# A mixture of experts unrolled and software-pipelined over its iterations, with the token buffer turned time-major

### Which function is being tuned?

```python
h = tok(x)                                   # 64 images -> (64, 256, 64)
# state space: a linear scan over the tokens, then
x = y @ W_C.T + b_C + (u @ W_D.T + b_D)      # forcing: u @ W_B.T + b_B
x = gelu(x); out = x * sigmoid(x) + u
h = layernorm(h + out)
# mixture
shared = relu(relu(h @ sW1 + sb1) @ sW2 + sb2) @ sW3 + sb3
all_out = [relu(relu(h @ eW1[e] + eb1[e]) @ eW2[e] + eb2[e]) @ eW3[e] + eb3[e] for e in range(4)]
topv, topi = top_k(softmax(h @ gW + gb), 2)
h = layernorm(h + shared + sum(softmax(topv) * all_out[topi]))
```

### What does the change do?

The columns of `hT` go from (sequence, image, token) order to time-major: 16 steps of the scan's chunk, each a run of 512 columns (256 for each half). VectorE's `tokens` scatters its 256 columns accordingly; `drive`, `direct` and the residual sums read runs of 256 columns; an iteration of the mixture takes two steps of one half, and the host puts the output back in order. The output of an iteration leaves in one transfer.

The mixture is written out as a Python loop over 18 rounds. In round i TensorE does the first and second layers of iteration i, the spreading and the third layers of iteration i - 1, and the output rows of iteration i - 2; the logits and the variance stay one ahead, and the centring is now one ahead. The ring has four banks and 19 uses an iteration; the sum of the third layers has a bank of its own (`bank_sum`), and the turned routing goes to `bank_base`. Of the ReLUs, VectorE has five instead of three: the second half of each expert's first layer and one of the shared second layer. `h2` has three buffers and `h2s` two.

```diff
         def tokens_at(h, n, steps):
-            return hT[:, h * HP:(h + 1) * HP].rearrange("p (n j) -> p j n", j=L)[:, n * steps:(n + 1) * steps]
+            return hT[:, :].rearrange("p (j n) -> p j n", j=L)[:, n * steps:(n + 1) * steps, h * HS:(h + 1) * HS]
+        def tokens_in(i):
+            return tokens_at(i // N_PIECE, i % N_PIECE, 2)
         def tokens_of(g):
-            return slice((g // 2) * HW + g % 2, (g // 2 + 1) * HW, 2)
+            return slice((g % 2) * HS + (g // 2) * P, (g % 2) * HS + (g // 2 + 1) * P)
-        mix_ring = banks[0:3] + banks[6:8]
+        bank_sum = banks[7]
+        mix_ring = banks[0:3] + banks[6:7]
...
             def store(i, p):
                 sp.wait_ge(out_ready, i + 1)
-                for a in range(2):
-                    for m in range(2):
-                        sp.dma_start(t["out"][2 * i + a, m].rearrange("(k f) c -> k f c", f=2),
-                                     out_t[:, p, a].rearrange("p (f m c) -> p f m c", f=2, m=2)[:, :, m]
-                                     ).then_inc(stored[p], 16)
+                sp.dma_start(t["out"][i], out_t[:, p].rearrange("p a n -> p (a n)")).then_inc(stored[p], 16)
...
             # TensorE
-                pe.matmul(bank_cen[:, :], centre, chunk(hT[:, :], i), start=True, stop=True).then_inc(centred_mm, 1)
+                pe.matmul(bank_cen[:, :], centre, tokens_in(i), start=True, stop=True).then_inc(centred_mm, 1)
...
+            def experts_first(i):
+                for e in range(E):
+                    pair = [claim("expert1", i, e, m) for m in range(2)]
+                    for m in range(2):
+                        rows = slice(C * m, C * m + C)
+                        pe.matmul(pair[m][:, :], ew1[rows, e, :], h2[rows, i % 3, :], start=True, stop=True).then_inc(ring_mm, 1)
+            def spread_routes(i):
+                pe.wait_ge(routing_low, i + 1)
+                for n in range(4):
+                    pe.matmul(claim("spread", i, n)[:, :], exact[0:N_ROUTE, H_SEL + n * P:H_SEL + (n + 1) * P],
+                              route[0:N_ROUTE, :], start=True, stop=True).then_inc(ring_mm, 1)
+                pe.wait_ge(sum_taken, i)
...

...
-            mixture(pe, mstep)
-            out_rows(ITERS - 1)
+            for i in range(ITERS + 2):
+                live, ahead, late = i < ITERS, i + 1 < ITERS, 1 <= i <= ITERS
+                if live:
+                    shared_first(i)
+                if ahead:
+                    centre_rows(i + 1)
+                if live:
+                    turn_logits(i)
+                if i >= 2:
+                    out_rows(i - 2)
+                if live:
+                    experts_first(i)
+                    shared_second(i)
+                if late:
+                    spread_routes(i - 1)
+                if ahead:
+                    variance(i + 1)
+                if live:
+                    experts_second(i)
+                if late:
+                    third_layers(i - 1)
+                if ahead:
+                    logits(i + 1)
+                if live:
+                    turn_routing(i)
...
             # VectorE
             def tokens(u, m):
-                dst = hT[:, :].rearrange("p (u b n) -> p u b n", b=2, n=PT)[:, u]
-                dve.scalar_tensor_tensor(dst, qp[:, :, 3 * PT:4 * PT], bqkv[:, 2:3],
-                                         means[:, m, 0, :].rearrange("p (b n) -> p b n", b=2),
+                dst = hT[:, :].rearrange("p (j u b n) -> p u b n j", j=L, b=2, n=NCK // 2)[:, u]
+                dve.scalar_tensor_tensor(dst, qp[:, :, 3 * PT:4 * PT].rearrange("p b (n j) -> p b n j", j=L), bqkv[:, 2:3],
+                                         means[:, m, 0, :].rearrange("p (b n j) -> p b n j", b=2, j=L),
                                          ALU.add, ALU.add).then_inc(tokens_ready, 1)
...
-            mixture(dve, mstep)
-            square_sum(ITERS - 1)
-            finish(ITERS - 1, (ITERS - 1) % 2)
+            for i in range(ITERS + 2):
+                live, ahead, late, behind = i < ITERS, i + 1 < ITERS, 1 <= i <= ITERS, i >= 2
+                if live:
+                    routing(i)
+                    gates(i)
+                    for e in range(E):
+                        relu_expert1(dve, i, e, 1)
+                    relu_shared2(dve, i, 1)
+                if behind:
+                    square_sum(i - 2)
+                if late:
+                    for n in range(4):
+                        weigh(i - 1, n)
+                if behind:
+                    finish(i - 2, i % 2)
+                if live:
+                    ranks(i)
+                    chosen(i)
+                if ahead:
+                    normed(i + 1)
+                if late:
+                    total(i - 1)
+                if live:
+                    route_low(i)
```

More of the change, by code:

```diff
@@ L68 @@
 N_PIECE = HP // CH
-STORE = 4 * 16
+STORE = 16
 VALUE_ORDER = (0, 2, 1, 3)
@@ L281, in build @@
         ring_mm = sem("ring_mm")
-        taken = [sem(f"taken{r}") for r in range(5)]
+        taken = [sem(f"taken{r}") for r in range(4)]
+        sum_mm = sem("sum_mm")
+        sum_taken = sem("sum_taken")
         weights_rounded = sem("weights_rounded")
@@ L322, in cut @@
             return a
-        h2 = cut(2 * CH).rearrange("p (i n) -> p i n", i=2)
+        h2 = cut(3 * CH).rearrange("p (i n) -> p i n", i=3)
         sq3 = cut(CH)
@@ new lines, in book @@
+        def book(*use):
+            slots[use] = len(slots)
+        for i in range(ITERS + 1):
+            if i < ITERS:
+                book("shared1", i)
+                for e in range(E):
+                    for m in range(2):
+                        book("expert1", i, e, m)
+                for m in range(2):
+                    book("shared2", i, m)
+            if i >= 1:
+                for n in range(4):
+                    book("spread", i - 1, n)
+            if i < ITERS:
+                for n in range(4):
+                    book("expert2", i, n)
@@ L397, in relu, with bank_of, wait_made, wait_taken @@
+        def bank_of(*use):
+            return mix_ring[slots[use] % RING]
+        def wait_made(eng, *use):
+            eng.wait_ge(ring_mm, slots[use] + 1)
+        def wait_taken(eng, *use):
+            eng.wait_ge(taken[slots[use] % RING], slots[use] // RING + 1)
+        def relu(eng, dst, bias, *use):
+            wait_made(eng, *use)
+            bank, done = bank_of(*use), taken[slots[use] % RING]
+            if eng is nc.vector:
                 eng.tensor_scalar(dst, bank[:, :], bias, 0.0, ALU.add, ALU.max).then_inc(done, 1)
@@ L399, in relu, with relu_shared1, relu_expert1, relu_shared2 @@
                 eng.activation(dst, bank[:, :], ACT.Relu, bias=bias).then_inc(done, 1)
+        def relu_shared1(eng, i):
+            if i >= 1:
+                wait_made(eng, "shared2", i - 1, 1)
+            relu(eng, h1s, ebias[:, 6:7], "shared1", i)
+        def relu_expert1(eng, i, e, m):
+            if i >= 1:
+                wait_made(eng, "expert2", i - 1, 2 * (e // 2) + m)
+            relu(eng, h1e[:, m, e], ebias[:, e:e + 1], "expert1", i, e, m)
+        def relu_shared2(eng, i, m):
+            if i >= 2:
+                eng.wait_ge(sum_mm, i - 1)
+            relu(eng, h2s[:, i % 2, m], ebias[:, 7:8], "shared2", i, m)
+        def relu_expert2(eng, i, n):
+            if i >= 1:
+                wait_taken(eng, "spread", i - 1, n)
+            relu(eng, h2e[:, n % 2, n // 2], ebias[:, 4 + n // 2:5 + n // 2], "expert2", i, n)
         def patch_sums(eng, u, m):
@@ L419, in in_order @@
         def in_order(a):
[L421 to L431, removed]
+            return a.rearrange("p (f a k) -> p a f k", a=2, f=2)
         def fixed(h, j):
@@ L539, in split_squares @@
                 pool.tensor_tensor(parts_q[:, 1, :], sq3, parts_q[:, 0, :].bitcast(F32), ALU.subtract).then_inc(squares_split, 1)
[L541 to L545, removed]
+            for i in range(1, ITERS):
+                split_squares(i)
         @block.scalar
@@ L732, in _ @@
-            mixture(act, mstep)
-            out_sq(ITERS - 1)
-            out_rstd(ITERS - 1)
+            for i in range(ITERS + 2):
+                live, ahead, behind = i < ITERS, i + 1 < ITERS, i >= 2
+                if live:
+                    act.wait_ge(logits_mm, i + 1)
+                    act.wait_ge(logits_turned, i)
+                    act.activation(lg_rows, bank_var[:, 0:P], ACT.Copy).then_inc(logits_copied, 1)
+                    relu_shared1(act, i)
+                if ahead:
+                    norm_sq(i + 1)
+                if live:
+                    act.wait_ge(logits_shifted, i + 1)
+                    act.activation(lgx, lgx, ACT.Exp).then_inc(logits_exp, 1)
+                if behind:
+                    out_sq(i - 2)
+                if live:
+                    relu_expert1(act, i, 0, 0)
+                    relu_expert1(act, i, 1, 0)
```

(173 more changed lines are left out.)

60 lines of the change are left out of this document (8 added, 52 removed).

### What did one profiled run look like?

The page is one execution under the profiler, slowest core; times in us unless marked ns, Lnnn a source line. Parts: engine busy times, 40 slices in busy tenths (PEclk is TensorE's granted clock), DMA queues, the critical chain, the costliest instruction groups (busy, mean ns, idle before and its releaser), DMA issues.

```text
span 997.9 us, 24586 instructions
## 1 busy us (share of the span) xinstructions
PE 937.3 (94%) x9608; PEld 368.2 (37%) x9608; DVE 743.0 (74%) x1261; ACT 501.4 (50%) x799; POOL 435.9 (44%) x259
## 2 busy tenths in 40 slices
PE   3799999999999999999999989996999999999996
PEld 1234344343433434334343433222333333333332
DVE  4687887878878788787887858995676666666664
ACT  3555454554545545454454412446655655646643
POOL 3677676776767767677676510000101001001000
PEclk9999999999999999999999999997999999999998
DMA  9468778787887878878788450000000000000000
GB/s 376 115 185 243 251 224 258 215 243 247 226 264 210 244 242 229 265 209 243 240 233 270 122 140 2 0 1 0 1 19 13 11 21 11 11 21 11 11 22 22
DMA packets 64150, 141.46 MB, mean 142 GB/s; under 512 B 22592, under 2 KB 22592, under 8 KB 55872
## 3 DMA queue, kind: packets, MB, share of 16 engines
q1 hardware_dynamic: 64064, 140.18, 48.2%
HBM read 68.85 MB, written 4.19 MB: 73 GB/s over the span
## 4 chain that ended last, share of the span: by engine, by line
PE 83%; DVE 10%; issue 2%; DMA 1%; POOL 1%; ACT 1%; SPq 0%; DVEq 0%; POOLq 0%
PE ring L801 21%; PE bank_ms L773 11%; PE qp L838 11%; PE bank_sq L773 6%; PE ring L994 5%; DVE sb_prodv L1166 4%; PE ring L1005 4%; PE bank_ms L1035 3%; PE qp L972 2%; PE bank_sq L994 2%; PE ring L988 2%; PE ring L935 2%; PE bank_ms L1005 2%; PE bank_ms L1027 2%; PE bank_sq L1014 1%
## 5 line engine op out<-in xcount | busy, mean ns | idle before, releaser
L801 PE MATMUL ring<-sb_arena,sb_wqkv 64*64 64x512 f32 x2048 | 266.3, 602 | 19.9 <-DVE sb_prodv L1166 17.6
L1166 DVE TENSOR_TENSOR sb_prodv<-ring,sb_wbc 128x1024 f32<-128x1024 f32 x128 | 154.0, 1206 | 32.7 <-PE ring L801 30.2
L1135 DVE TENSOR_TENSOR sb_prodk<-ring,sb_qbuf 128x1024 f32<-128x1024 f32 x128 | 153.3, 1220 | 18.1 <-PE ring L801 15.5
L537 POOL TENSOR_TENSOR sb_parts_q<-sb_arena,sb_const 128x512 fp32r<-128x512 f32 x15 | 15.6, 1039 | 305.8 <-ACT sb_arena L657 305.8
L406 POOL TENSOR_TENSOR sb_rows<-sb_arena 128x2048 f32<-128x2048 f32 x31 | 141.5, 4564 | 16.7 <-DMA sb_arena<-x 16.6
L838 PEld LDWEIGHTS qp<-sb_prodv,sb_tok_w 64*64 64x64 f32 x4096 | 119.6, 133 | 54.7 <-issue 51.4
L838 PE MATMUL qp<-sb_prodv,sb_tok_w 64*64 64x128 f32 x4096 | 128.4, 269 | 2.5 <-DVE sb_prodv L1166 2.5
L580 ACT ACTIVATE sb_xsq<-sb_arena 128x2048 f32<-128x2048 f32 x64 | 118.4, 1896 | 10.0 <-DMA sb_arena<-x 10.0
L801 PEld LDWEIGHTS ring<-sb_arena,sb_wqkv 64*64 64x64 f32 x2048 | 58.5, 131 | 153.4 <-issue 81.8
L503 POOL TENSOR_TENSOR sb_score<-sb_score,sb_smx 128x512 f32<-128x512 f32 x32 | 40.9, 1277 | 82.3 <-DVE sb_smx L1149 82.3
L408 POOL TENSOR_TENSOR sb_rows<-sb_rows 128x1024 f32<-128x1024 f32 x31 | 74.0, 2386 | 2.4
(11 more groups left out here) (202 smaller groups left out, 1480.4 us busy)
## 6 DMA issues: line engine op xcount, KB each, us to landing
sb_arena<-x SPq DMA_DIRECT2D x64, 1024.0 KB, 8.6
sb_wbc<-sb_wgt SPq DMA_DIRECT2D x256, 256.0 KB, 5.7
out<-sb_arena SPq DMA_DIRECT2D x64, 64.0 KB, 1.9
sb_rest_w<-rest_w SPq DMA_DIRECT2D x1, 918.5 KB, 22.6
sb_const<-const SPq DMA_DIRECT2D x1, 264.5 KB, 3.0
sb_tok_w<-tok_w SPq DMA_DIRECT2D x1, 260.5 KB, 2.9
sb_const<-const SPq DMA_DIRECT2D x1, 256.0 KB, 22.6
```

What stands on the lines that cost most here:

```text
L801: mm = pe.matmul(ring[slot][C * half:C * half + C, i, :], image_block(w, i), x[C * i:C * i + C, m, half, c], start=True, stop=True)
L1135: dve.tensor_tensor(by_pixel(prodk[:, c]), by_pixel(ring[c % 2][:, :, :]), q[:, :, None, :].to_broadcast([P, 2, N_PIX, G32]), ALU.mult).th ...
L1166: dve.tensor_tensor(prodv[:, :, :, G32 * c:G32 * (c + 1)], by_pixel(ring[k % 2][:, :, :]), by_pixel(wbc[:, c]), ALU.mult).then_inc(values_ ...
```

### How long did it take before?

| | us |
|---|---|
| median of three runs | 1000.75 |
| profiled execution, its own time | 999.74 |
| its span | 997.9 |
| TensorE busy in the span | 937.3 (94%) |
| VectorE, ScalarE, GpSimd busy | 743.0, 501.4, 435.9 |
| tokenizer ends (last projection) | about 614 |
| mixture, first shared layer starts | 694.3 |
| one iteration of the mixture (713.02 to 731.50, starts of the first shared layer) | 18.48 |
| last VectorE instruction ends | 993.11 |

### What did the forecast say?

Bound by a TensorE, VectorE and residual-sum chain before the mixture, by TensorE in it. From 1000.75 us, minus 13.3 ahead of and behind the mixture and net minus 2 in it gave 985.5 us, range 977 to 996.

### What happened to the run time?

New time over old: 0.9958, so close to no change.

| | before | after |
|---|---|---|
| median of eight runs, us | 1000.35 | 994.93 |
| ratio, 95% interval | | 0.9958 (0.9940 to 0.9976) |
| profiled execution: its time, its span, us | 999.74, 997.9 | 993.78, 991.7 |
| first normalised rows of the mixture end (VectorE), us | 691.79 | 680.34 |
| second iteration starts (first shared layer), us | 713.02 | 696.91 |

The kernel became 0.4% faster, 5.4 us by the medians, where 15 us had been forecast. Between the two profiled executions the span fell by 6.2 us: 11.45 us up to the first normalised rows, 2.16 us behind the last VectorE instruction (4.79 us before, 2.63 us after), and in between the mixture grew by 7.4 us.

The account below looks back on a forecast made before the run.

Parts of the forecast that it names:

- the steady iteration of the mixture: In the mixture, each of 16 iterations was to take 0.3 us less from fewer changeovers, 5 us in all.
- the other terms together: Outside the steady iterations: minus 13.3 us ahead of and behind the mixture, plus 3 us for the drain.
- Eight direct matmuls: Second half's direct matmuls in the chain ahead of the mixture: 0.86 instead of 1.72 us each, minus 6.9 us.
- The drive matmuls: Ahead of the mixture: 3.4 us from four, about 1 us from others, the rest hidden behind the scan.
- The four ahead of the last projection: Four drive matmuls in the state space part, ahead of the last projection: to give 3.4 us.
- The first ones of each half: First drive matmuls of each half, ahead of the mixture: to give about 1 us more.
- The residual sums: Last four sums before the mixture, 7.43 us, to halve; an exponential then becomes the release: minus 1.3 us.
- The slower scatter of the tokens: Tokens' scattered write on VectorE, ahead of the mixture: falls in VectorE's idle time, no cost counted.
- The output transfer: At the kernel's end, one output transfer instead of four: minus 0.7 us, an estimate.
- The start and the drain of the pipeline: Last iteration's routing, weighing and third layers have no other matmuls to hide behind: plus 3 us.
- fewer changeovers between matmuls: TensorE in the mixture: minus 0.3 us in each of 16 iterations, 5 us in all.
- the way to slower: Mixture: TensorE waits for ring banks VectorE frees after the gates, 16 times 1.2 us; 1004 us; slower 0.05.

### Why was the prediction partly wrong?

The direction was right (faster), the size was not: 15 us were forecast and 5.4 us measured. The main cause is the steady iteration of the mixture. It was to become 0.3 us shorter and became 0.17 us longer, because TensorE now waits 1.58 us in every iteration for ring banks that ReLUs give back late, and that is more than the 1.41 us of busy time that the new order saves. Between the two profiled executions the span fell by 6.2 us where 15.3 had been forecast, and the iterations account for all of the 9.1 us between the two: 5 us less were forecast for them and 4.67 us more measured, while the other terms together came out 0.6 us better than forecast. Done alone, the time-major layout with the single output transfer (and the loop written out) gives 13.5 us (986.1 against 999.6 us), and the pipelining alone costs 10 us (1009.76 against 999.6 us).

**Ahead of the mixture two terms held and one was a third too high.** Eight direct matmuls at a stride of 16 were to cost 6.9 us less on contiguous columns. They took 13.73 us in the chain before (6.86 + 3.43 + 1.72 + 1.72) and 6.87 us after: 6.86 us. The Trainium skill, SBUF — State Buffer, section "Door 1: The DMA port swizzle", says that SBUF is read in lines of 16 bytes and that an access which moves to a new line each time pays a penalty. This trace agrees: at a stride of 64 bytes a matmul took 1.72 us, on contiguous columns 0.86 us. The drive matmuls were to give 4.4 us and gave 3.25 us (the chain reaches the state space output matmuls at 653.78 instead of 657.03). The four ahead of the last projection gave 3.1 us of the 3.4 forecast. The first ones of each half, put at 1 us, gave nothing: from the write of the last tokens to those output matmuls it took 42.94 us before and 42.95 us after, as VectorE sets the pace there (busy for 15.8 of the 16 us from 616 to 632 us before, for all 16 after). The residual sums were to give 1.3 us and gave 1.31 us (10.38 us from the last GELU's start to the first normalised rows before, 9.07 us after). The slower scatter of the tokens, 687 instead of 484 ns, cost nothing in the tokenizer, as forecast. The last one stands in the chain and took 0.67 instead of 0.48 us, but the 42.95 us behind its start are no longer than before.

**The output transfer was sized too low.** An estimate of 0.7 us; the end behind the last VectorE instruction went from 4.79 to 2.63 us, 2.16 us less. The timeline shows why: the four issues of the last output took 2.74 us on the queue's engine (SP) before, the one issue after took 0.33 us.

```profile
993.29 2.74 SPq L481 DMA_DIRECT2D out<-sb_arena  x4
...
989.24 0.33 SPq L509 DMA_DIRECT2D out<-sb_arena  x1
```

**The start and the drain of the pipeline held.** A loss of 3 us was forecast. From the first normalised rows to the second iteration the time fell from 21.23 to 16.57 us, as the first iteration has no third layers to do; from the start of the last iteration to the last VectorE instruction it grew from 21.76 to 29.16 us. Together that is plus 2.74 us.

**The step that failed is the steady iteration.** It was to become 0.3 us shorter, and became 0.17 us longer (18.48 to 18.65). Both of its parts were mis-sized. The gain from fewer changeovers between matmuls, put at 0.3 us without a row behind it, was 1.2 to 1.4 us: TensorE's busy time fell from 18.48 to 17.07 us. About 0.2 us of that are probably waits that the old order hid as busy time, since ReLUs that leave out half of their columns shortened its iteration from 18.43 to 18.21 us. The new order puts matmuls of one shape next to each other (all four experts' first layers and the shared second layer; the second layers of the experts and all third layers), and changes the shape of its matmuls 7 times instead of 15 in an iteration, counted in the code. The chain of the kernel before shows what one change costs. L1005 is an expert's second layer, L981 a matmul of another shape:

```profile
701.68 1.01 PE bank_ms L1005 x4
702.68 1.72 PE ring L1005 x8
704.40 0.53 PE qp L981 x4
704.93 1.01 PE ring L1005 x4
```

Four records take 1.01 us beside another shape, and 0.86 us (half of the eight) in a row of their kind. After the change the twelve records behind the first four of the same layer all run at that pace:

```profile
708.62 1.01 PE ring L1030 x4
709.62 0.86 PE bank_sq L1030 x4
710.48 1.72 PE ring L1030 x8
```

That is about 0.15 us for each change; 8 changes fewer would be 1.2 us, an estimate from those rows. The Trainium skill, TensorEngine Tiling (Array Packing), section "Key Properties", says that changing the tiling mode drains TensorE. These rows agree with it. No run changes the number of changeovers alone.

The other part, waiting for the ring, was named as the way to slower, at 1.2 us an iteration and 1004 us, and got a chance of 5%. It came, at 1.58 us. That the kernel became faster all the same is luck: the gain from the order, forecast at a quarter of its size or less, covered most of it. The prediction should have counted the waits as the likely case: the logits' turning, the gates' 3 us behind it and the four banks that experts 0 and 1 fill in 2 us stood in the diff and in the trace. The waits and their cause were shown directly: with VectorE's ReLUs of experts 0 and 1 moved ahead of the gates, the wait in front of expert 2 fell from 1.04 to 0.19 us and an iteration from 18.65 to 18.18 us. With ReLUs that leave out half of their columns on top, an iteration fell to 17.43 us and the kernel to 973.28 us. There is luck in the 3 us of the gates too. In the last iteration of the kernel before they held a ReLU of 0.75 us, which the new order moves behind them; in its place their last small step took 1.09 instead of 0.19 us, ending with an instruction of GpSimd. By these rows that step could account for 0.9 of the 1.04 us (an estimate); no run separates it from the order.

**A term was missing: the clock.** In the profiled execution after, TensorE ran at 1.2 instead of 2.4 GHz for some 3 us, just behind that iteration's waits (the third number from the end is the granted clock):

```profile
912.00:914.00 2.00, 1.75 (x6) 1.03 (x6) 2.00 (x4) 0.70 (x3) 0.00 (x0) 0.89 0.00 0
914.00:916.00 2.00, 2.00 (x6) 0.53 (x6) 2.00 (x5) 1.32 (x2) 0.00 (x0) 0.50 0.00 0
916.00:918.00 2.00, 2.00 (x10) 0.66 (x8) 1.76 (x9) 0.99 (x2) 0.00 (x0) 0.76 0.34 131
```

That iteration took 20.62 us instead of 18.65, 2.0 us more. From 700 to 980 us the clock stayed at 1.00 in the kernel before and with the layout alone. The runs of the full change spread from 993.78 us at a mean clock of 0.985 to 999.97 us at 0.974. The Trainium skill, TensorE: Matmul & The Clock Gate, section "A second HAM failure mode: psum-queue depth-cycling", tells of a kernel whose short idle times while it cycles through PSUM banks make the clock go back and forth. The traces agree so far, as the drops seen between 715 and 980 us are in kernels that wait for ring banks: the full change (one) and the kernel with two ReLUs ahead of the gates (two, in iterations of 21.43 and 19.75 us instead of 18.18). No run here takes the idle time away and leaves all else, so that the idle time causes the drops is likely and not shown. Where 0.4 us of idle time was left in an iteration, the clock read 1.00 in each of six windows of 40 us.

The sum of the stages is complete: minus 11.45 us up to the first normalised rows, minus 4.66 us to the second iteration, plus 4.67 us over iterations 1 to 14 (2.0 of it the clock, 2.1 in twelve of the others and 0.6 in the last of them), plus 7.40 us in the drain and minus 2.16 us at the end are minus 6.2 us, the difference of the two spans.

### What carries over to other kernels?

A full TensorE is not a TensorE at its best: look for matmuls of one shape that cost more beside another shape than in a row of their own kind, and group them. When a new order takes banks from a ring, work out for each bank when its consumer is free, not only how fast it is: an engine that has 3 us of small dependent steps in its program ahead of one ReLU holds up the ring for all uses behind it. And measure the parts of a combined change one by one; here the layout gave 13.5 us and the pipelining cost 10.

### What did the runs show of the hardware that was not expected?

- Four small output transfers issued back to back held the queue's engine for 2.74 us, one took 0.33 us, while the landing took 1.9 to 2.0 us in both cases.
- A clock drop of TensorE in a stretch of 40 us in which it was busy for 36.53 us: granted clock 0.50 from 914 to 916 us, behind waits of 1.04, 0.51 and 0.37 us in the 7 us before. Twelve other iterations of that execution, with nearly the same waits, saw none.
- The last of VectorE's small steps of the gates, 128x32 elements, took 1.09 us in most iterations of the full change (median of 16), ending in the iteration looked at within 0.04 us of a GpSimd instruction on 128x512 elements, and 0.19 us with two ReLUs ahead of the gates, where GpSimd had finished. Two other steps of the gates took 0.19 us while GpSimd was at work, so not every step is held up; what sets this one apart no run shows.
